# Linear attention in fp32 on transposed features, its score banks emptied by two engines

### What is the reference?

```python
qkv = x @ w_qkv.T + b_qkv
q, k, v = (to_heads(u) for u in jnp.split(qkv, 3, axis=-1))
q_prime = jax.nn.elu(q) + 1.0
k_prime = jax.nn.elu(k) + 1.0
kv_cumsum = jnp.cumsum(jnp.einsum('bhtd,bhte->bhtde', k_prime, v), axis=2)
context = jnp.einsum('bhtd,bhtde->bhte', q_prime, kv_cumsum)
norm = jnp.einsum('bhtd,bhtd->bht', q_prime, jnp.cumsum(k_prime, axis=2))
out = context / (norm[..., None] + EPS)
return out @ w_out.T + b_out
```

### Which lines change?

Queries and keys are now projected transposed, channels on partitions and the 256 tokens along the free axis, so no bf16 stack and no transposes of it are needed. The norms come from a running sum of the keys along the free axis (a scan), and the queries are divided by them before the scores. Scores and context are fp32 matmuls. GpSimd makes four copies of the keys, each with all but every fourth head zeroed, so that a 32-row group of channels holds one head. The context of a chunk is made transposed, in four groups of 32 output channels. Of the four score banks of a chunk, VectorE multiplies two by the triangle; in the other two a matmul first puts -3e38 above the diagonal and ScalarE empties them with Relu. A sequence's inputs are split one slot earlier.

```diff
-            def feats(b, h):
...
+            def feats(b, par):
+                dve.wait_ge(xa, n(b, XA, "ex"))
...
+                v.scalar_tensor_tensor(out=feat[:, par, :, :].rearrange("p q t -> p (q t)"), in0=ex[:, :],
+                                       scalar=1.0, in1=p_qk[:, :], op0=ALU.min, op1=ALU.max).then_inc(xv, 1)
+            def key_sums(b, par):
...
+                v.tensor_tensor_scan(cum[:, :], ones32[:, :], feat[:, par, 1, :], 0.0, ALU.mult, ALU.add)\
+                    .then_inc(xv, 1)
+            def norms(b):
+                dve.wait_ge(xt, n(b, XT, "den"))
...
+                v.tensor_scalar(den[:, :], p_den, EPS_ATT, None, ALU.add).then_inc(xv, 1)
...
+                v.reciprocal(rec[:, :], den[:, :]).then_inc(xv, 1)
+            def queries(b, par):
+                dve.wait_ge(xt, n(b, XT, "rT"))
...
+                v.tensor_tensor(qn[:, par, :], p_rT, feat[:, par, 0, :], ALU.mult).then_inc(xv, 1)
...
+                def mask(c, j):
+                    dve.wait_ge(yt, n(b, YT, f"sc{c}"))
...
+                    v.tensor_tensor(am[:, c, j, :, :], p_sc[j][:, :].rearrange("p (r t) -> p r t", r=R), m,
                                     ALU.mult).then_inc(yv, 1)
-                def scores_low(h, r):
...
-                    v.tensor_tensor(am_hl[:, 1, r, :, :], am32[:, r, :, :], am_hl[:, 0, r, :, :], ALU.subtract)\
```

On GpSimd (all splits of scores, of the stack, of values and of the state go), ScalarE and TensorE:

```diff
+            def keys_by_rank(b, par):
+                pool.wait_ge(xv, n(b, XV, "f"))
...
+                for r in range(R):
+                    g.tensor_scalar(kz[:, par, r, :], feat[:, par, 1, :], rank[:, r:r + 1], 1.0, ALU.mult,
+                                    ALU.mult).then_inc(xp, 1)
+            def queries_by_sums(b, par):
+                pool.wait_ge(xv, n(b, XV, "cum"))
...
+                g.tensor_tensor(qc[:, :], feat[:, par, 0, :], cum[:, :], ALU.mult).then_inc(xp, 1)
+            def reciprocals_by_row(b):
+                pool.wait_ge(xv, n(b, XV, "rec"))
...
+                def causal(c, j):
+                    act.wait_ge(yt, n(b, YT, f"sc{c}"))
...
+                    a.activation(am[:, c, j, :, :], p_sc[j][:, :].rearrange("p (r t) -> p r t", r=R), ACT.Relu)\
+                        .then_inc(ya, 1)
...
+                def scores(c):
+                    pe.wait_ge(xv, n(b, XV, "qn"))
+                    pe.wait_ge(xp, n(b, XP, "kz3"))
...
+                    for j in QA[c]:
+                        t.matmul(p_sc[j][:, :], identb[:, :], later[:, :, :].rearrange("p r t -> p (r t)"),
+                                 start=True, stop=False, skip_group_check=True)
+                    for r in range(R):
+                        for j in range(J):
+                            ins = t.matmul(p_sc[j][:, r * P:(r + 1) * P],
+                                           kz[DZ * j:DZ * j + DZ, par, r, c * P:(c + 1) * P],
+                                           qn[DZ * j:DZ * j + DZ, par, c * P:(c + 1) * P],
+                                           start=(r == 0 and j in QD[c]), stop=(r == R - 1), skip_group_check=True)
...
+                def context(c):
...
+                    for r in range(R):
+                        for j in range(J):
+                            z = vz[:, par, c, j, :, :].rearrange("p r x -> p (r x)")[:, r * DZ:(r + 1) * DZ]
+                            ins = t.matmul(p_ctx[DZ * j:DZ * j + DZ, c * P:(c + 1) * P], z, am[:, c, j, r, :],
+                                           start=(c == 0 and r == 0), stop=(c == 0 and r == R - 1),
+                                           skip_group_check=True)
```

More of the change, by code:

```diff
@@ L59, in build @@
     NC_CH = TOK // (P * ROWS_C)
[L62 to L73, removed]
+    QD = ((0, 1), (0, 1))
+    QA = ((2, 3), (2, 3))
+    XT = ["qk", "v", "kn", "den", "rT"]
+    XA = ["ex", "v0", "v1", "kn"]
+    XV = ["f", "cum", "den", "rec", "qn"]
+    XP = ["kz0", "kz1", "kz2", "kz3", "qc", "rr"]
+    YT = ["sc0", "S", "sc1", "ctx0", "ctx"]
+    YA = [f"e{c}{j}" for c in range(2) for j in QA[c]] + ["cn"]
+    YV = [f"e0{j}" for j in QD[0]] + ["sm"] + [f"e1{j}" for j in QD[1]]
+    WT = ["proj"]
+    WA = ["x10", "x11"]
     WV = ["res", "bn0", "bn1", "ag0", "ag1", "nmean", "ve"]
@@ L107, in build @@
         trib = sb("trib", [P, P], bf16)
-        onesb = sb("onesb", [P, P], bf16)
-        head_mask = sb("head_mask", [P, J, R, DV])
+        onesb = sb("onesb", [P, T], bf16)
+        ones32 = sb("ones32", [P, T])
+        later = sb("later", [P, J, P], bf16)
+        same_head = sb("same_head", [P, H, DH])
+        head_of = sb("head_of", [P, H])
+        rank = sb("rank", [P, R])
         iota_c = sb("iota_c", [P, CAP], bf16)
@@ L130, in build @@
         x32 = sb("x32", [P, 2, 2, C])
[L131 to L144, removed]
+        xh = sb("xh", [P, 2, T], bf16)
+        xl = sb("xl", [P, 2, T], bf16)
+        ex = sb("ex", [P, 2 * T])
+        feat = sb("feat", [P, 2, 2, T])
+        cum = sb("cum", [P, T])
+        qc = sb("qc", [P, T])
+        kz = sb("kz", [P, 2, R, T])
+        qn = sb("qn", [P, 2, T])
+        vz = sb("vz", [P, 2, 2, J, R, DP])
+        kn = sb("kn", [P, 2, P])
+        sm = sb("sm", [P, P])
+        am = sb("am", [P, 2, J, R, P])
         den = sb("den", [P, 2 * H])
         rec = sb("rec", [P, 2 * H])
-        cn = sb("cn", [P, 2, C])
-        cT = sb("cT", [P, 2, P])
+        rr = sb("rr", [P, 2, H, DH])
+        cn = sb("cn", [P, T])
         r32 = sb("r32", [P, 2, C])
@@ L211, in build @@
         bank = [ctx.enter_context(nc.psum_tensor(f"bank{i}", [P, 512], fp32)) for i in range(8)]
[L212 to L221, removed]
+        p_qk = bank[0]
+        p_d = bank[0]
+        p_v = bank[1][:, 0:2 * C]
+        p_kn = bank[1][:, 2 * C:3 * C]
+        p_z = bank[1]
+        p_den = bank[2][:, 0:2 * H]
+        p_y = bank[2][:, 0:2 * C]
+        p_rT = bank[2][:, 2 * C:2 * C + T]
+        p_ctx = bank[3][:, 0:T]
+        p_S = bank[3][:, T:T + P]
+        p_sc = bank[4:8]
         UP = ((bank[0], bank[1]), (bank[2], bank[3]), (bank[6], bank[7]), (bank[0],))
@@ L371, in slot @@
                                  x1[:, 1 - par, :, :]).then_inc(acc_stored, 16)
-            slots_a(sp, slot, ahead=2)
+            slots_a(sp, slot, ahead=3)
             def load_rows(e, par):
@@ L439, in _ @@
             link(g.tensor_copy(identb[:, :], ident[:, :]))
-            link(g.memset(v32[:, :, :, :, :], 1.0))
             link(g.memset(minus_one[:, :], -1.0))
             g.memset(onesb[:, :], 1.0).then_inc(setup_p, 1)
+            link(g.memset(rank[:, :], 0.0))
+            for j in range(J):
+                link(g.affine_select(out=rank[:, :], in_=rank[:, :], compare_op=ALU.not_equal, fill=1.0,
+                                     base=-DZ * j, pattern=[[-DH, R]], channel_multiplier=1))
+            for j in range(J):
+                for d in range(1, DH):
+                    link(g.affine_select(out=rank[:, :], in_=rank[:, :], compare_op=ALU.not_equal, fill=1.0,
+                                         base=-DZ * j - d, pattern=[[-DH, R]], channel_multiplier=1))
+            link(g.memset(vz[:, :, :, :, :, :], 0.0))
+            link(g.memset(ones32[:, :], 1.0))
+            link(g.memset(same_head[:, :, :], 1.0))
+            link(g.affine_select(out=same_head[:, :, :], in_=same_head[:, :, :], compare_op=ALU.is_ge, fill=0.0,
+                                 base=0, pattern=[[-DH, H], [0, DH]], channel_multiplier=1))
+            link(g.affine_select(out=same_head[:, :, :], in_=same_head[:, :, :], compare_op=ALU.is_ge, fill=0.0,
+                                 base=DH - 1, pattern=[[DH, H], [0, DH]], channel_multiplier=-1))
+            link(g.tensor_copy(head_of[:, :], same_head[:, :, 0]))
             link(g.memset(tri[:, :], 1.0))
@@ L505, in v_low, with x_low @@
[L505 to L511, removed]
+            def x_low(b, par):
+                pool.wait_ge(xt_high, b + 1)
+                if since(b, 2):
+                    pool.wait_ge(xt, prev2(b, XT, "v"))
+                g.tensor_tensor(xl[:, par, :], xT32[:, :], xh[:, par, :], ALU.subtract).then_inc(xt_low, 1)
@@ L603, in slot @@
                 if do_x:
-                    v_low(bx, 0, o)
-                    v_low(bx, 1, o)
+                    queries_by_sums(bx, o)
+                if do_f:
+                    x_low(b + 2, par)
+                if do_z:
+                    prob_parts()
+                if do_x:
+                    reciprocals_by_row(bx)
                 if do_z:
@@ L876, in slot @@
                 if do_y:
-                    mask(0, 0)
-                    mask(0, 1)
+                    for j in QD[0]:
+                        mask(0, j)
+                if do_x:
+                    feats(bx, o)
+                if do_w:
+                    residual()
+                if do_y:
+                    state()
+                if do_x:
+                    key_sums(bx, o)
+                if do_w:
+                    statistics()
+                if do_z:
```

(273 more changed lines are left out.)

376 lines of the change are left out of this document (106 added, 270 removed).

### Where does the old version spend its time?

How to read it: one execution, slowest core, us unless ns; L and a number is a source line. 1 busy time by engine, 2 the same in 40 slices (tenths; PEclk the granted TensorE clock), 3 DMA queues, 4 the chain that set the end, 5 groups by cost and what they waited for, 6 DMA issues and landing times. The chain is left out here.

```text
span 1075.7 us, 31881 instructions
## 1 busy us (share of the span) xinstructions
PE 888.2 (83%) x9024; PEld 571.0 (53%) x9064; DVE 827.1 (77%) x1993; ACT 660.3 (61%) x1506; POOL 832.6 (77%) x928
## 2 busy tenths in 40 slices
PE   4888898988989989899898967997989889898900
PEld 2656565665665656566566632554555546455500
DVE  4599888988898888988888964876868677685625
ACT  4667777777776777767777744554545445454408
POOL 6778788787887888878878752878787787888754
PEclk9997666666676676766767657999989899998955
DMA  0030000000000000000010001334343343423355
GB/s 28 22 99 19 23 27 16 21 26 21 27 16 21 27 21 27 16 21 27 16 32 16 24 13 39 56 31 60 31 63 56 34 58 30 59 26 33 31 117 220
DMA packets 66892, 41.55 MB, mean 39 GB/s; under 512 B 14666, under 2 KB 64588, under 8 KB 66844
## 3 DMA queue, kind: packets, MB, share of 16 engines
q0 software_dynamic: 23040, 10.50, 10.7%
q1 hardware_dynamic: 43804, 30.46, 9.4%
HBM read 19.68 MB, written 21.25 MB: 38 GB/s over the span
## 5 line engine op out<-in xcount | busy, mean ns | idle before, releaser
L619 POOL DMA_INDIRECT acc<-eo,idx x160 | 266.8, 1667 | 82.0 <-issue 67.7
L547 POOL TENSOR_TENSOR am<-am 128x512 bf16<-128x512 f32 x192 | 247.1, 1306 | 74.9 <-ACT am L1131 71.7
L728 DVE TENSOR_TENSOR am<-bank,tri 128x512 f32<-128x512 f32 x256 | 171.3, 681 | 36.2 <-PE bank L1358 33.6
L1220 ACT ACTIVATE sil<-bank 128x512 f32<-128x512 f32 (+1 forms) x160 | 95.2, 595 | 124.0 <-PE bank L1508 118.6
L1131 ACT ACTIVATE am<-am 128x512 bf16<-128x512 f32 x256 | 157.5, 623 | 18.0 <-DVE am L728 15.9
L949 DVE TENSOR_TENSOR am<-sil,bank 128x512 f32<-128x512 f32 (+1 forms) x160 | 108.4, 683 | 41.9 <-ACT sil L1220 41.1
L1358 PE MATMUL bank<-qkT 32*128 32x128 bf16 x1024 | 132.1, 291 | 2.6 <-DVE am L728 1.6
L1212 ACT ACTIVATE gh<-am 128x512 bf16<-128x512 f32 (+1 forms) x160 | 99.7, 623 | 50.0 <-DVE am L949 49.2
L1507 PE MATMUL bank<-xdl,wh 128*128 (+1 forms) x280 | 107.9, 385 | 10.9 <-issue 5.9
L1506 PE MATMUL bank<-xdh,wh 128*128 (+1 forms) x240 | 92.3, 384 | 24.2 <-DVE am L949 24.1
L1376 PE MATMUL bank<-vh,am 128*128 128x9 bf16 x1024 | 101.9, 171 | 7.8 <-DVE s L746 3.6
(11 more groups left out here) (164 smaller groups left out, 2292.2 us busy)
## 6 DMA issues: line engine op xcount, KB each, us to landing
wst<-w SPq DMA_DIRECT2D x24, 192.0 KB
xT<-x_t SPq DMA_DIRECT2D x32, 128.0 KB, 2.1
x<-x SPq DMA_DIRECT2D x32, 128.0 KB, 2.1
acc<-x SPq DMA_DIRECT2D x32, 128.0 KB, 1.8
xdh<-acc SPq DMA_DIRECT2D x8, 512.0 KB, 4.1
out<-xdh SPq DMA_DIRECT2D x8, 512.0 KB, 2.8
acc<-eo,idx POOLq DMA_INDIRECT x160, 3.3
acc<-zrow SPq DMA_DIRECT2D x1, 1280.0 KB, 6.9
```

Source lines behind the costliest of these rows:

```text
L547: g.tensor_tensor(am_hl[:, 1, r, :, :], am32[:, r, :, :], am_hl[:, 0, r, :, :], ALU.subtract)\
L619: g.indirect_dma_start(out=acc, out_offset=bass.IndirectOffsetOnAxis(ap=idx[:, par, c * SUB + s:c * SUB + s + 1], axis=0), in_=eo[:, cpar, ...
L728: v.tensor_tensor(am32[:, r, :, :], p_sc[r % 2][:, :].rearrange("p (j t) -> p j t", j=J), m, ALU.mult).then_inc(yv, 1)
```

### How long did it take before?

| | |
|---|---|
| median of 3 runs | 1079.84 us |
| span of the profiled execution | 1075.7 us |
| TensorE busy | 888.2 us (83%) |
| VectorE busy | 827.1 us (77%) |
| GpSimd busy | 832.6 us (77%) |
| ScalarE busy | 660.3 us (61%) |

### Did it help?

The edit cost 9.9% of the run time.

The changed kernel took 1186.88 us (median of 4 runs, 1186.02 to 1190.8), against 1079.97 us of the kernel before in the same session: a ratio of 1.0988, 95% interval 1.0954 to 1.1023. It is 107 us slower.

What follows compares the result with a forecast made beforehand. The prediction took TensorE and the in-slot chain to bound a slot of 15.3 us, from 19.2: 32 x 3.9 = 125 us less, some 5 us more setup, expert stage unchanged, giving 960 us, range 870 to 1060.

Steps and rivals of the forecast that it cites:

- The work of each engine: Attention slot: VectorE near 13 us, GpSimd near 8, TensorE some 15, so TensorE and the in-slot chain decide.
- the old context rows: TensorE, per slot: 9 us of old context work goes, along with 4 us of scores.
- The fp32 matmuls four at a time: TensorE scores and context: 64 added fp32 matmuls go round four row or column groups on separate banks, 10 us a slot.
- the way to slower that was named: TensorE: fp32 groups overlap only two at a time, 26 us a slot, 1300 us; chance of slower 0.22.
- The serial price: TensorE: 0.6 us for each fp32 matmul, from line 1331's two passes; 64 would take 39 us a slot if serial.
- The hint that the forecast had taken from the old scores: TensorE: eight old scores over two row groups took 0.41 us, four of one 0.60, hinting that groups overlap.
- The waits between engines shrink: Attention slot: engines, all near full before, wait on each other less as their work falls; no separate size given.
- The slot of 15.3 us: Attention stage: expected time of one 256-token slot after the change, from 19.2 us before.
- The chain inside a slot: Projection, exp, feature, sums, norm, reciprocal, scores: said to decide the slot together with TensorE; no size given.
- Setup, 5 us more: Setup: some 5 us more, added once to the total.
- the expert stage: Expert stage: expected unchanged.

### Why was the prediction wrong?

The forecast was 960 us (870 to 1060) and the kernel took 1186.88 us. The main cause: TensorE, which runs its instructions in a fixed order, stands idle, nearly all of it waiting for other engines, for 6.1 us of each 21.9 us slot, where it stood 2.4 us of 19.1 before; its own work fell, from 16.7 to 15.8 us. Two waits make most of it: for the router's exponential, whose logits share a PSUM bank with the next value projection (2.4 us a slot), and for VectorE's late emptying of the dispatch bank (1.5 us). With the row maximum left out of the router, and the second dispatch eviction moved up, and all else as changed, the kernel took 1070.61 us, 116 us less and 1% less than before the change (which still had the row maximum); TensorE's idle time fell to 3.7 us a slot.

- **The work of each engine: near, on TensorE by luck.** Expected per slot were some 13 us on VectorE, 8 on GpSimd, 15 on TensorE. Measured from 300 to 420 us: 58.93 / 120 x 21.91 = 10.8, 33.34 / 120 x 21.91 = 6.1, and 15.8 us. On TensorE two errors nearly cancelled. The sum took off 9 us for the old context rows; that is the busy time of their three lines added up, each like this one in the kernel before from 60 to 540 us:

```profile
L1376 PE MATMUL bank<-vh,am 128*128 128x9 bf16 x792 | 78.7, 171 | 4.5 <-DVE s L746 0.5
```

  The instructions of the three lines alternate and overlap, and taken together they held TensorE for only 3.5 us a slot. Against that, the new fp32 blocks cost 7 us and not the 10 that were added.
- **The fp32 matmuls four at a time: right, and cheaper than priced.** Expected were 10 us a slot, against 39 if serial at 0.6 us a matmul. The timeline of one slot of the kernel after has four blocks of 32 passes:

```profile
305.77 1.93 PE L1286 MATMUL bank<-am,vz 128*32 128x128 f32 x32
...
309.44 1.17 PE L1263 MATMUL bank<-qn,kz 32*128 32x128 f32 x32
...
318.83 2.09 PE L1263 MATMUL bank<-qn,kz 32*128 32x128 f32 x32
...
321.26 1.77 PE L1286 MATMUL bank<-am,vz 128*32 128x128 f32 x32
```

  1.93 + 1.17 + 2.09 + 1.77 = 7.0 us. So the way to slower that was named, groups overlapping only two at a time at 1300 us, did not come; the kernel got slower in another way. The serial price was too high as well. At full clock two passes of the full-array fp32 projection take 0.39 us together and one alone 0.275, so they follow each other by 0.11 us:

```profile
311.44 0.39 PE L1331 MATMUL bank<-wo,cn 128*128 128x128 f32 x2
```

  Serial, 64 matmuls would take an estimated 64 x 2 x 0.11 = 14 us at full clock. The block at 309.44 us, also at full clock, took (1.17 - 0.27) / 31 = 0.029 us from pass to pass (0.27 us is one pass alone), a quarter of 0.11. The Trainium skill, "TensorEngine Tiling (Array Packing)", "Key Properties", says that tiles load and multiply independently. The trace agrees with these numbers. The hint that the forecast had taken from the old scores, 0.41 us for eight over two row groups against 0.60 for four in one, was in good part the clock, which fell from full to half at 304.7 us, between the two.
- **"The waits between engines shrink": the step that failed.** The slot of 15.3 us was TensorE's 15 us of work with 0.3 us of waiting, as if lighter engines wait less. The waiting was 6.1 us, so this term makes 5.8 of the 6.6 us that the slot was off. The chain inside a slot (projection, exp, feature, sums, norm, reciprocal, scores) was named and not added up. What was not read from the diff: which results share a bank, and where in VectorE's fixed order their readers stand. A lighter VectorE does not help a maximum that stands behind a scan, when TensorE can't go on before it. The slot came out at 21.91 us.
- **Setup, 5 us more: too small.** The first scores came 20.4 us later. With 32 x 6.6 us from the slots, these 15 us more make up 226 of the 227 us between forecast and measurement; the expert stage was unchanged, as forecast (1.2 us). With the 32 small selections and the clearing on GpSimd replaced by three additions, the kernel took 1172.74 us, 14 us less.
- **The split of the emptying between VectorE and ScalarE: no cause.** TensorE's list of waits has none for the emptying of a score bank, and with all four banks emptied by VectorE the kernel took 1203.47 us, 17 us more.

What stays open: the other 10 us of the longer setup; and whether the kernel before would gain from the same edits, which was not run.

### What carries over to other kernels?

When a change makes every engine lighter, don't forecast from busy sums: walk one slot in the order of the engine that ends it, and for each of its instructions that takes over a bank ask who reads that bank last and what stands ahead of that reader in its own queue. A new operation put into a queue delays all that stands behind it, also results that another engine needs at once, and a bank shared by two stages ties their chains together. Small constant-building instructions ahead of the first slot went into the time in full here.

### What was not expected of the hardware?

TensorE's granted clock often dropped inside these very waits, and such a wait costs twice. The trace of the kernel after has 42 falls of the clock from 60 to 540 us: 20 lie in the 21 waits for the exponential, 5 in waits of over 1 us of the dispatch, and 17 elsewhere. Windows of 1 us of the kernel after (the third figure is TensorE's busy us; the clock stands third from the end):

```profile
309.00:310.00 1.00, 0.86 (x18) 0.56 (x21) 0.00 (x0) 0.44 (x1) 0.00 (x0) 0.96 0.00 0
...
314.00:315.00 1.00, 0.38 (x4) 0.29 (x3) 1.00 (x3) 0.00 (x0) 1.00 (x3) 1.00 0.00 0
315.00:316.00 1.00, 0.00 (x0) 0.00 (x0) 0.64 (x5) 0.00 (x0) 0.83 (x2) 0.95 0.00 0
316.00:317.00 1.00, 0.00 (x0) 0.00 (x0) 0.88 (x4) 0.61 (x4) 0.34 (x1) 0.50 0.00 0
317.00:318.00 1.00, 0.98 (x8) 0.98 (x10) 0.00 (x0) 0.00 (x0) 0.92 (x3) 0.50 0.00 0
...
319.00:320.00 1.00, 1.00 (x20) 1.00 (x24) 0.00 (x0) 0.00 (x0) 0.00 (x0) 0.50 0.00 0
```

The clock is full (2.4 GHz) until TensorE has stood idle, is half (1.2 GHz) at the end of the wait, and stays half for the scores that follow: the block of 32 score passes that started at 309.44 us at full clock took 1.17 us, the one at 318.83 us at half clock 2.09 us. The Trainium skill, "TensorE: Matmul & The Clock Gate", Part 1, has low clock as the default that activity lifts. The trace agrees: the clock is 0.50 behind the wait, and 0.96 in the window from 309 us, ahead of which TensorE had been at work. The clock is part of what the edits gave back: with the dispatch eviction moved up alone, the clock fell 33 times in the same 480 us, and TensorE's idle time fell only from 6.1 to 5.4 us a slot, and its busy time from 15.8 to 14.5 us, at a granted clock of 0.81 in place of 0.72. The clock is no reason for the loss itself, as it was no higher before (0.69), and TensorE's work a slot was longer there (16.7 us).
